# Neighbour sums of a spiral scan regrouped by level, with idle matmuls added at both scan entries

**Profiler page.** One profiled execution on the slowest core, in us unless ns is written; L12 is line 12 of the kernel. 1 busy time (PEld: TensorE's weight loads), 2 busy tenths in 40 slices (PEclk: granted clock), 3 DMA queues, 4 the chain that ended last, 5 costly groups with the idle time before them and its releaser, 6 DMA issues.

```text
span 881.0 us, 20964 instructions; the slowest of 8 cores (879.0 to 881.0 us)
## 1 busy us (share of the span) xinstructions
PE 813.4 (92%) x4292; PEld 532.3 (60%) x4292; DVE 590.8 (67%) x2260; ACT 560.8 (64%) x1338; POOL 459.8 (52%) x1188
## 2 busy tenths in 40 slices
PE   2878999999999999999999999999897899999998
PEld 1666777778863444444555555555465677767775
DVE  2876665556758777777777777776577666555564
ACT  4356676435657888877888888888535667643332
POOL 2878664452101655555555555556767867545210
PEclk9899999999999999999999999999989999999999
DMA  7000000000000000000000000000000000001012
GB/s 219 8 1 3 1 2 2 2 1 8 2 20 13 15 14 15 14 14 9 9 13 15 13 14 14 15 14 2 3 1 1 2 3 1 2 13 47 28 50 61
DMA packets 18185, 15.08 MB, mean 17 GB/s; under 512 B 6544, under 2 KB 14736, under 8 KB 18064
## 3 DMA queue, kind: packets, MB, share of 16 engines
q1 hardware_dynamic: 17200, 13.22, 5.7%
q10 hardware_dynamic: 864, 0.53, 0.3%
HBM read 5.22 MB, written 4.33 MB: 11 GB/s over the span
## 4 chain that ended last, share of the span: by engine, by line
PE 69%; issue 9%; POOL 9%; DVE 6%; ACT 4%; DMA 2%; SPq 0%; POOLq 0%; DVEq 0%; ACTq 0%
PE psum L1604 14%; PE psum L1728 11%; PE psum L1557 11%; PE psum L1611 9%; PE psum L1572 4%; PE psum L1687 4%; PE psum L1751 3%; POOL probs_low L975 2%; PE psum L1736 2%; ACT hidden L1398 2%; PE psum L1734 2%; PE psum L1733 2%; PE psum L1708 2%; DVE pre L1128 2%; POOL near L822 2%
## 5 line engine op out<-in xcount | busy, mean ns | idle before, releaser
L1398 ACT ACTIVATE hidden<-pre,reach 128x40 f32<-128x40 f32 (+14 forms) x488 | 144.6, 342 | 202.4 <-DVE pre L1126 167.9
L975 POOL TENSOR_TENSOR probs_low<-probs,probs_high 128x512 fp32r<-128x512 f32 x128 | 164.4, 1284 | 141.7 <-DVE probs_high L1266 140.5
L1238 DVE TENSOR_REDUCE top<-psum 128x1 f32<-128x1024 f32 x128 | 156.1, 1224 | 60.5 <-PE psum L1708 59.2
L945 POOL TENSOR_TENSOR near<-near,state 128x8 f32<-128x8 f32 (+4 forms) x458 | 97.6, 232 | 186.0 <-DVE state L1183 179.5
L1604 PEld LDWEIGHTS psum<-hidden,w_wide 128*128 128x128 f32 x984 | 136.1, 190 | 91.3 <-issue 87.4
L1604 PE MATMUL psum<-hidden,w_wide 128*128 128x40 f32 (+15 forms) x984 | 156.2, 280 | 28.3 <-ACT hidden L1398 25.8
L1464 ACT ACTIVATE probs<-psum 128x512 f32<-128x512 f32 x256 | 138.6, 595 | 38.2 <-PE psum L1687 37.2
L1470 ACT ACTIVATE psum<-psum,top 128x1024 f32<-128x1024 f32 x128 | 139.4, 1089 | 27.1 <-DVE top L1238 27.1
L1611 PE MATMUL psum<-idle 128*128 128x512 bf16 (+1 forms) x526 | 145.6, 376 | 3.6 <-ACT state L1341 3.6
L1557 PE MATMUL psum<-near,w_sum 128*128 128x32 f32 (+8 forms) x728 | 109.9, 288 | 6.2 <-POOL near L819 2.7
L1126 DVE TENSOR_TENSOR pre<-psum,ready 128x32 f32<-128x32 f32 (+14 forms) x476 | 84.9, 211 | 33.1 <-PE psum L1604 32.8
(11 more groups left out here) (129 smaller groups left out, 1169.5 us busy)
## 6 DMA issues: line engine op xcount, KB each, us to landing
kq<-kq SPq DMA_DIRECT2D x29, 128.0 KB, 2.2
state<-x_cells SPq DMA_DIRECT2D x7, 512.0 KB, 12.1
y_cells<-state SPq DMA_DIRECT2D x7, 512.0 KB, 3.2
kq<-shift_row SPq DMA_DIRECT2D x61, 4.0 KB
state<-x_cells SPq DMA_DIRECT2D x2, 256.0 KB, 14.8
y_cells<-state SPq DMA_DIRECT2D x2, 256.0 KB, 2.6
kq<-kq_more SPq DMA_DIRECT2D x3, 128.0 KB, 2.2
w_own<-L_conv_w ACTq DMA_DIRECT2D x2, 128.0 KB, 9.9
```

The costliest lines, as they stand in the source:

```text
L975: nc.gpsimd.tensor_tensor(probs_low[n % 2][:], probs[u % PROBS], probs_high[n % 2][:], ALU.subtract).then_inc(probs_split, 1)
L1238: nc.vector.reduce_max(top[i % 2][:, m:m + 1], rows_ps(i, m)[:], AX_X, negate=True).then_inc(row_max, 1)
L1398: nc.scalar.activation(hidden[lv % 2][h][:, 0:wide], pre[lv % 2][:, h, 0:wide], ACT.Tanh, scale=reach[n][:, h:h + 1]).then_inc(tanh_done, 1)
```

**Old kernel.**

- median of 3 runs: 883.45 us (882.13 to 885.51)
- the profiled execution's own time: 882.59 us
- its span on the slowest core: 881.0 us (879.0 to 881.0 over the cores)
- busy share of the span: TensorE 92%, VectorE 67%, ScalarE 64%, GpSimd 52%
- first scan: about 18 to 257 us
- attention: about 257 to 648 us
- second scan: about 648 us to the end

**Reference program.**

```
scan layer (w1: 256x256, w2: 256, w_y: 128), cells in spiral order from the centre:
    for ci, neighbours in path:
        local = g[:, ci]
        neigh = mean of g over the 2 to 4 grid neighbours of ci   # some already updated, some not
        y     = tanh(concat(local, neigh) @ w1 + b1) @ w2 + b2
        g[:, ci] = local + y * w_y
attention layer: q, k, v = x@Wq+bq, x@Wk+bk, x@Wv+bv; out = gamma * softmax(q k^T) v + x
                 (the second attention layer has no gamma)
network: scan, attention, attention, scan
```

**Change tried.** The order of the first sums becomes: early part of images 0 to 4, early part of images 5 to 7, late part of all eight images in one pass. In the attention jobs only the early part of images 0 to 4 is done, spread over the same 16 steps. A second edit puts two idle matmuls after the near products of batch 0 (level 0), and a third lets `fill` give idle matmuls to levels 1 and 2 (by its formula one and two), where it gave none.

```diff
+ALL_IMAGES = slice(0, IMAGES)
+def first_order(n, engine):
+    early, late = range(FIRST_PART[engine]), range(FIRST_PART[engine], len(FIRST_SUMS[engine]))
+    parts = [(GROUPS[0], early), (GROUPS[1], early), (ALL_IMAGES, late)]
+    out = []
+    for images, numbers in parts:
+        start = len(out)
+        out += [(images, m, start + FIRST_SUMS[engine][m][1]) for m in numbers]
+    return out, [len(out) - (len(late) if part == 0 else 0) for part in range(2)]
+FIRST_ORDER = [{engine: first_order(n, engine)[0] for engine in SHARES} for n in range(2)]
+FIRST_DONE = [{engine: first_order(n, engine)[1] for engine in SHARES} for n in range(2)]
+FIRST_ATTENDED = {engine: FIRST_PART[engine] for engine in SHARES}
...
-OWN_WARM = 1
+OWN_WARM, NEAR_WARM = 1, 2
...
 def first_count(n, engine, part):
-    total = len(FIRST_SUMS[engine])
-    return ((n + 1) * len(GROUPS) - 1) * total + (total if part else FIRST_PART[engine])
+    return sum(len(FIRST_ORDER[m][engine]) for m in range(n)) + FIRST_DONE[n][engine][part]
 def fill(lv):
-    if lv < 3:
+    if lv < 1:
         return 0
...
-    def first_sums_of(engine, wait_ge, op, n, group, numbers):
-        start = (n * len(GROUPS) + group) * len(FIRST_SUMS[engine])
-        wait_ge(copied, copies(n) + GROUPS[group].stop if group == 0 else copies(n + 1))
-        for m in numbers:
-            offset, before, kind, block, _ = FIRST_SUMS[engine][m]
+    def copied_for(n, images):
+        return copies(n + 1) if images.stop == IMAGES else copies(n) + images.stop
+    def first_sums_of(engine, wait_ge, op, n, numbers):
+        start = n * len(FIRST_ORDER[0][engine])
+        for number in numbers:
+            images, m, before_number = FIRST_ORDER[n][engine][number]
+            _, before, kind, block, _ = FIRST_SUMS[engine][m]
+            wait_ge(copied, copied_for(n, images))
             if before:
-                wait_ge(first_summed[engine], start + offset + before)
-            first_sum(op, n, before, kind, block, GROUPS[group]).then_inc(first_summed[engine], 1)
+                wait_ge(first_summed[engine], start + before_number)
+            first_sum(op, n, before, kind, block, images).then_inc(first_summed[engine], 1)
...
     def attended_first_sums(engine, wait_ge, op, j, s):
         step, steps = (j - (JOBS - 2)) * MT + s, 2 * MT
         if 0 <= step < steps:
-            total = len(FIRST_SUMS[engine])
-            numbers = range(step * total // steps, (step + 1) * total // steps)
-            if numbers:
-                first_sums_of(engine, wait_ge, op, 1, 0, numbers)
+            total = FIRST_ATTENDED[engine]
+            first_sums_of(engine, wait_ge, op, 1, range(step * total // steps, (step + 1) * total // steps))
...
         def scan(n):     # GpSimd; VectorE's is changed in the same way
-            for group in range(n, len(GROUPS)):
-                first_sums_of("gpsimd", pool.wait_ge, nc.gpsimd, n, group, range(len(FIRST_SUMS["gpsimd"])))
+            first_sums_of("gpsimd", pool.wait_ge, nc.gpsimd, n,
+                          range(n * FIRST_ATTENDED["gpsimd"], len(FIRST_ORDER[n]["gpsimd"])))
...
             for batch in range(FIRST_NEAR):     # TensorE
                 near_products(n, batch)
+                if batch == 0:
+                    idle_products(NEAR_WARM)
```

More of the change, by code:

```diff
@@ L1189, in scan @@
         def scan(n):
-            for group in range(n, len(GROUPS)):
-                first_sums_of("vector", dve.wait_ge, nc.vector, n, group, range(len(FIRST_SUMS["vector"])))
+            first_sums_of("vector", dve.wait_ge, nc.vector, n,
+                          range(n * FIRST_ATTENDED["vector"], len(FIRST_ORDER[n]["vector"])))
             outer_sums(n, 0)
```

**After the run.** New time over old: 1.0037, so close to no change.

The changed kernel is slower, by 0.4%. Its median is 887.62 us against 884.13 us for the kernel before, measured beside it; the ratio is 1.0037, with a 95% interval of 1.0026 to 1.0049, so about 3.3 us. The medians are over all 20 executions of each kernel, and the ratio leaves out the few in which the cores of one die ran slowed down. The profiled execution took 885.43 us, with a span of 883.8 us on the slowest core (881.4 to 883.8 over the cores).

A forecast was written before the change was run, and what follows sets the result against it. The prediction placed the effect in the first few levels of both scans, with attention paced by TensorE. From 883.45 us it took 2.0 (first scan), added 1.5 (second scan) and took 0.4 (attention): 882.6 us, range 879.3 to 885.4.

The forecast's parts named there:

- Second scan: 1.5 us lost.: Second scan's entry: late pass of about 5 us delays the first level by 2.1 us, partly absorbed by TensorE's lateness; 1.5 us lost.
- First scan: 2.0 us gained, whether the clock stays up or not.: First scan's entry: TensorE's 2.71 us gap before batch 1's near products mostly closes; 2.0 us gained at either clock level.
- VectorE's queue reaches level 1 about 2 us earlier: First scan, level 0 to 1: despite a late pass of about 5 us, VectorE reaches level 1 about 2 us earlier.
- Attention: 0.4 us gained.: Attention, paced by TensorE: taking half of the sums out of its last two jobs gives about 0.4 us.
- The idle matmuls come too late to stop the clock's fall: Second scan's entry: added idle matmuls cannot stop TensorE's clock falling; at levels 1 and 2 they fit in waits.
- The way to a slower time: Both scans: the second loses the whole 2.1 us, the first gains nothing because GpSimd's queue binds; 885.2 us.

**Why the prediction missed: the second scan's price was too small, and attention lost where a gain was counted.**

The forecast was 882.6 us, no change, with a range of 879.3 to 885.4. The kernel measured 887.62 us against 884.13 us before, ratio 1.0037 (1.0026 to 1.0049). Of the 5.0 us between forecast and measured time 0.7 us is the kernel before, whose median had been 883.45 us; the rest is in three terms of the sum: the first scan (0.7 us), the second scan (1.9 us) and attention (1.8 us in the slowest core). Right were that the first scan would gain, that the second would lose, and that the whole would stay within 0.5%.

The main cause: the late sums (levels 4 to 9) of images 0 to 4 used to be made inside the last two attention jobs, where VectorE has room, and now stand in VectorE's list between the last state copy (ScalarE copies each image's cells before a scan, and the sums wait for that) and level 1 of the second scan, where nothing hides them. Level 1's tanh moved from 10.0 to 12.7 us after the last copy, and the second scan's end from 232.3 to 235.7 us after it. With the second scan's sums alone back in the old order, level 1 came at 10.8 us and the whole ratio fell from 1.0037 to 1.0021 (1.0012 to 1.0029).

**"Second scan: 1.5 us lost."** This is the step that failed: it was 3.4 us. The prediction took 2.1 us for the late pass, and assumed that a slow TensorE, whose step of level 1 came late anyway, would absorb part. The late pass grew by 2.3 us (2.87 to 5.13 us), close to the estimate of about 5 us. The early part, taken as unchanged, grew by 0.4 us, and nine short sums are most of it:

```profile
649.91 1.38 DVE L822 TENSOR_TENSOR near<-state,near 128x6 f32<-128x6 f32 x9
```

```profile
649.17 1.73 DVE L836 TENSOR_TENSOR near<-state,near 128x6 f32<-128x6 f32 x9
```

The first line is the kernel before. In the changed kernel a wait stands in front of each sum; with one wait for each group of images the nine took 1.39 us, but the late part grew by about as much, so that level 1 moved by 0.1 us only. And little was absorbed: level 2 was later by 2.3 us and level 10 by 3.1 us. Time that another engine seems to waste beside a list can be taken only once; the list itself then ends last.

**"First scan: 2.0 us gained, whether the clock stays up or not."** Right in direction, too large: 1.3 us at level 122. TensorE's gap before the near products of batch 1 closed as forecast (2.71 to 0.86 us), so level 1's step no longer came late (0.55 us after its tanh began, 2.87 before, in the slowest cores), and level 2 came 1.4 us earlier (17.47 to 16.04 us). That it doesn't hang on the clock was right too: with the new order and without the added idle matmuls the clock fell in six of eight cores between 27 and 35 us, and level 2 still came at 16.0 us.

The step that failed here is "VectorE's queue reaches level 1 about 2 us earlier": level 1's tanh came 0.26 us earlier (13.13 to 12.87 us after the last copy, median of the eight cores). The late sums of images 0 to 4 were in part hidden already, behind the loading of the last images: before, VectorE still needed 2.4 us for them after the last copy, then 2.2 us for the early and 3.4 us for the late part of images 5 to 7, 8.1 us in all. In the changed kernel the early part took 3.0 us and the late part of all eight images 5.4 us, 8.4 us in all (medians of the eight cores). So VectorE's list didn't get shorter; level 1 came earlier because TensorE no longer held VectorE up behind the list, where it had waited for it twice, 0.40 and 0.27 us in the slowest core. Two lines before, and two after:

```profile
25.79 0.46 DVE L822 TENSOR_TENSOR near<-state 128x6 f32<-128x6 f32 x3
...
31.45 1.62 DVE L822 TENSOR_TENSOR near<-state 128x256 f32<-128x256 f32 x4
```

```profile
22.15 0.96 DVE L836 TENSOR_TENSOR near<-state 128x6 f32<-128x6 f32 x3 [1.43 <-ACT state L1356]
...
30.55 1.61 DVE L836 TENSOR_TENSOR near<-state 128x256 f32<-128x256 f32 x4
```

The last copy ended at 22.85 us in the first core (5) and at 22.05 us in the second (1); the sums with 256 columns are the first behind the list.

Level 3 then gave 0.8 us back. The likely reason is that more of VectorE's outer sums of level 2 fall beside long sums of GpSimd. The same eight operations took 2.39 us before, core 5, and 3.36 us after, core 1:

```profile
41.63 2.39 DVE L822 TENSOR_TENSOR near<-state,near 128x8 f32<-128x8 f32 x8
```

```profile
38.70 3.36 DVE L836 TENSOR_TENSOR near<-state,near 128x8 f32<-128x8 f32 x8
```

By the Trainium skill, page "SBUF — State Buffer", section "Who interferes with whom", a VectorE instruction with two SBUF inputs contends with a GpSimd instruction that reads SBUF. The traces agree: in the changed kernel the first of the eight lasts 0.78 us beside a GpSimd sum of 1.07 us, and before 0.45 us beside one of 0.54 us; each ends within 0.03 us of that sum.

**"Attention: 0.4 us gained."** This step failed as well. In cores whose clock stayed up attention took 386.7 to 386.8 us with half of the sums gone, and 386.5 to 386.8 us before: its pace was TensorE's, as the prediction said, so nothing was to be had. What the prediction left out is that the clock can fall inside attention. In 5 of 8 cores of the changed kernel TensorE fell to the lower clock once there, at 282 to 283 us or at 618 us, and those took 387.8 to 388.2 us. The profile of the kernel before has no such core. All six variants have three to six of them, and the kernel with nothing but the first scan reordered, one wait per group and no added idle matmul stayed at a ratio of 1.0019 (0.9999 to 1.0039) although its first scan gained 0.7 us; five of its cores have such a fall. By the Trainium skill, page "TensorE: Matmul & The Clock Gate", Part 1, the chip's watch over TensorE runs freely and doesn't start with the kernel, so the same work can meet it at another moment; that some cores of one execution fall and others don't, with the same program, agrees with it.

This isn't a matter of the slowest core alone. The median core of the changed kernel took 883.65 us from its first to its last instruction over 17 executions, and the median core of the kernel before 879.6 and 879.9 us in two sets of 22. So the typical core lost about 3.9 us, no less than the slowest. With the second scan alone in the old order the median core took 882.0 us, with the new order without the added idle matmuls 883.45, with the first scan alone reordered 880.95, with the waits alone 881.2 and with the idle matmuls alone 879.8 us.

**"The idle matmuls come too late to stop the clock's fall"** at the second entry, and fit in waits elsewhere. Both right. The fall at the second entry is there in all eight cores of the changed kernel, beginning at 649 to 653 us. Alone the idle matmuls gave a ratio of 1.0004 (0.9991 to 1.0018), and the new order without them kept the loss, 1.0034 (1.0021 to 1.0047). That they fill what is left of TensorE's gap in the first scan is borne out for the clock: with them alone it fell in all eight cores from 27 to 29 us on, with the new order alone in six, and with both, in the changed kernel, in none before 35 us. It gained no time there.

**The way to a slower time** that was named, the second scan losing all of 2.1 us and the first gaining nothing (885.2 us), had the right place and too small a size: 2.1 was 3.4 us, and attention's slowest core added 1.4 us. Its other half didn't happen: the first scan gained 1.3 us.

What stays open: the parts that the traces show add up to the measured loss (second scan +3.4, first scan -1.3, attention +1.3 us in the median core), but what brings the clock's falls in attention isn't shown. The new order in the first scan may bring them: with nothing else changed the median core was 1.05 us slower than that of the kernel before over 11 executions, while in the profile the two scans together were 0.3 us faster. But it can't be the order alone: the idle matmuls alone and the waits alone, in the old order, had three and four such cores in their profiles. The kernel before isn't free of them in all its executions either, as far as its spans tell: in the 44 executions of those two sets 7 of 352 cores took 884.1 to 885.8 us at a granted clock of 0.978 to 0.983, where its profile has 879.0 to 881.0 us; in the kernel with the idle matmuls alone two cores with 884.0 and 884.3 us spent 390.6 and 390.7 us in attention. And after the second scan's sums were put back, its level 1 was still 0.8 us late; the waits in front of every sum, alone, cost 0.6 us there.

**What to carry to other kernels.**

Work that a busy stage hides costs nothing there, and its whole duration once it is moved to an entry where its engine's list ends last: merging two passes into one saved 4.3 us of VectorE's busy time here and cost 3.4 us of the second scan. Loading hides work as well as attention does: of the late sums of images 0 to 4 that the change moved in the first scan, VectorE had made all but 2.4 us before the last image was loaded. Price such a move by the whole list on the engine from the last input to the first consumer, the early part and the waits between short operations included, and let idle time on another engine absorb it only down to that list's own end. Where the time is that of the slowest of several cores, an event that only some cores have counts in full once it strikes the slowest; compare the median cores too, which tell whether the typical core moved (here 3.9 us, against 3.3 us in the measured time).

**What the runs showed of the hardware that wasn't expected.**

- A wait that is long satisfied isn't free between short VectorE operations, but it has no fixed price. In the changed kernel nine sums of 3 to 21 columns took 1.73 us with a wait in front of each and 1.39 us with one wait for the group, about 0.04 us for each. In the same comparison the late part over eight images, with sums of up to 384 columns, took 5.13 and 5.46 us, so that level 1 moved by 0.1 us. As the only change to the kernel before, the waits left the early part of the second entry at 2.6 us, made the late part of three images 3.5 instead of 2.9 us, and came to 0.5 and 0.6 us at level 1 of the two scans.
- One fall of the granted clock inside attention (mean 0.79 from 280 to 288 us) made that core's attention 1.1 to 1.4 us longer (387.8 to 388.2 against 386.7 to 386.8 us), and it struck 5 of 8 cores that run the same program. Two cores of the kernel with the idle matmuls alone had a fall of twice that length at 283 to 284 us and another at 621 us, and 390.6 and 390.7 us.
- Kernels whose instructions in these levels are the same took 96.7 to 97.2 us from level 60 to level 122 of the second scan in the median core: 97.2 in the changed kernel and in the one with the new order alone, 97.1 with the second scan in the old order, 96.9 with the waits alone, 96.8 with the idle matmuls alone, and 96.7 in the kernel before, with one wait per group, and with the first scan alone reordered. At level 97 of the changed kernel it is one pause of VectorE: its second addition starts 0.39 us after the first instead of 0.09 us. What causes such pauses isn't settled.
